# VectorE's transposes joined into whole or half groups, and more single products split in two parts

## The diff under test

A group's transposes are issued as pieces: single chunks in row 0 of the first layer, whole groups in rows 1 to 8 and in the second run, halves in rows 9 to 15. A piece waits until all of its chunks have landed. FAR_AHEAD goes from 20 to 16 units. In the first layer columns 11, 13 and 15 are split whole from rows 8, 3 and 3 on, where it was row 12 for all; in the second run column 13 is split whole for rows under 6 and column 11 for rows under 2. The features of those columns are split on GpSimd earlier to match.

```diff
@@ -26,7 +26,7 @@
 NHI = 3
 NROOM = 7
 TURN_AHEAD = 12
-FAR_AHEAD = 20
+FAR_AHEAD = 16
 HI_AHEAD = 5
 LO_AHEAD = 4
 ALONE_AHEAD = 4
@@ -34,7 +34,9 @@
 DENSE_AT = 11
 RELU_AT = 14
 TAIL = 16
-HALF_FROM, ALL_FROM = 3, 12
+
+HALF_FROM = 3
+ALL_FROM = {11: 8, 13: 3, 15: 3}
 LN_EPS = 1e-5
 OUT_EPS = 1e-4
 ROOT_START = 1597463007.0
@@ -50,14 +52,27 @@
         self.n, self.job, self.second, self.r, self.cols, self.first = n, job, second, r, cols, first
         self.units = UT * len(cols)
-
-def split_second(c, t):
-    return c > NB // 2 and c % 2 == 1 and (t < 2 or c == NB - 1)
+    def pieces(self):
+
+
+        size = 1 if not self.second and self.r == 0 else UT if self.second or self.r <= UPPER_TO else 2
+        return [(t, t + size) for t in range(0, UT, size)]
+
+    def piece(self, t):
+        return [(a, b) for a, b in self.pieces() if a <= t < b][0]
+
+
+def split_second(r, c, t):
+
+
+    if c < NB // 2 or c % 2 == 0:
+        return False
+    return t < 2 or c == 15 or c == 13 and r < 6 or c == 11 and r < 2
 def split_to(r, c):
-    return 0 if c % 2 == 0 or r < HALF_FROM else UT // 2 if r < ALL_FROM else UT
+    return 0 if c % 2 == 0 or r < HALF_FROM else UT // 2 if r < ALL_FROM.get(c, NB) else UT
 class Unit:
@@ -67,8 +82,7 @@
         self.both = not group.second and c < group.r
-
-        self.split = self.both or (split_second(c, t) if group.second else t < split_to(group.r, c))
+        self.split = self.both or (split_second(group.r, c, t) if group.second else t < split_to(group.r, c))
 def spread(a, b):
@@ -167,10 +181,11 @@
     ahead = {}
-    for r in (HALF_FROM, ALL_FROM):
+    for r in sorted({HALF_FROM, *ALL_FROM.values()}):
         done = {unit.c: unit.u for unit in units if unit.group.job == r - 1}
         ahead[r - 1] = [(c, split_to(r - 1, c), split_to(r, c), done[c])
-                        for c in sorted(done, key=lambda c: done[c]) if c > r - 1 and c % 2]
+                        for c in sorted(done, key=lambda c: done[c])
+                        if c > r - 1 and split_to(r - 1, c) < split_to(r, c)]
     n_ahead, count = {}, 0
     for r in sorted(ahead):
         for c, a, b, _ in ahead[r]:
@@ -186,7 +201,8 @@
     upper = [0, 1, 2, 7, 8]
     rest = None
     in_order = [3, 4, 5, 0, 1, 2, 6]
-    place, before, landed, held = [], [], [], {}
+    place, before, held = [], [], {}
+    landed, in_buffer, turns_to = {}, {}, []
     for g in groups:
         if g.n == n_first:
             in_order[3:6] = sorted(range(NBUF), key=lambda k: held[k][-1].n)
@@ -198,7 +214,10 @@
         before.append(held[k][-1] if k in held else None)
         held.setdefault(k, []).append(g)
         place.append(k)
-        landed.append(64 * len(held[k]))
+        for a, b in g.pieces():
+            in_buffer[k, b - 1] = in_buffer.get((k, b - 1), 0) + 64 * (b - a)
+            landed[g.n, a] = in_buffer[k, b - 1]
+        turns_to.append((turns_to[-1] if turns_to else 0) + len(g.pieces()))
     def taken_over(g):
@@ -221,13 +240,13 @@
         at = max(at + 5, free_at(g)) if taken_over(g) else max(at, free_at(g))
         loads_at.setdefault(at, []).append(g)
-    chunk_at = {}
+    turn_at = {}
     at = -FAR_AHEAD
     for g in groups:
         far = g.second or g.r <= UPPER_TO
-        for t in range(UT):
-            at = max(at, g.first - (FAR_AHEAD if far else TURN_AHEAD) + t * len(g.cols))
-            chunk_at.setdefault(at, []).append((g, t))
+        for a, b in g.pieces():
+            at = max(at, g.first - (FAR_AHEAD if far else TURN_AHEAD) + a * len(g.cols))
+            turn_at.setdefault(at, []).append((g, a, b))
     a_chunks = adj.rearrange("(S w b t i) (C q k) -> S b t C q i w k",
                              w=4, b=4, t=UT, i=Q, q=4, k=B)
@@ -409,11 +428,13 @@
             wide_k = len(g.cols) * P
             at = (g.cols[0] % 4) * P
             for t in range(UT):
+
+                last = g.piece(t)[1] - 1
                 for q in (2 * half, 2 * half + 1):
                     dst = buffer[q * Q:(q + 1) * Q, t * 4 * wide_k:(t + 1) * 4 * wide_k]
                     src = a_chunks[g.r // 4, g.r % 4, t, g.cols[0] // 4, q]
                     queue.dma_start(dst.rearrange("p (w k) -> p w k", w=4),
-                                    src[:, :, at:at + wide_k]).then_inc(chunk_loaded[k][t], 16)
+                                    src[:, :, at:at + wide_k]).then_inc(chunk_loaded[k][last], 16)
         def load_x(queue, g, half):
             for c in g.cols:
@@ -464,7 +485,7 @@
                         pe.wait_ge(z_ready, z_order.index(c) + 1 if c < NB - 1 else NB)
                 if not unit.split:
                     if t % 2 == 0:
-                        pe.wait_ge(turned, UT * (g.n + 1))
+                        pe.wait_ge(turned, turns_to[g.n])
                     product(dst, x_full[:, c, t, :], unit_of(room(g), unit), start=start
                             ).then_inc(mul_done, 1)
                     return
@@ -514,7 +535,7 @@
         def _(act):
             def high(unit):
                 pair = split_at[unit.u]
-                act.wait_ge(turned, UT * (unit.group.n + 1))
+                act.wait_ge(turned, turns_to[unit.group.n])
                 if hi_free[pair]:
                     act.wait_ge(mul_done, hi_free[pair])
                 nc.scalar.activation(high_of(pair), pair_of(room(unit.group), unit), ACT.Copy
@@ -575,10 +596,10 @@
         @block.vector
         def _(dve):
-            def turn(g, t):
+            def turn(g, a, b):
                 size = Q * g.units * 4
-                dve.wait_ge(chunk_loaded[place[g.n]][t], landed[g.n])
-                chunk = room(g)[:, t * size:(t + 1) * size]
+                dve.wait_ge(chunk_loaded[place[g.n]][b - 1], landed[g.n, a])
+                chunk = room(g)[:, a * size:b * size]
                 nc.vector.transpose(chunk, chunk).then_inc(turned, 1)
             def low(unit):
@@ -622,8 +643,8 @@
                                          ).then_inc(inv_done, 1)
             for u in range(-FAR_AHEAD, NU + TAIL):
-                for g, t in chunk_at.get(u, []):
-                    turn(g, t)
+                for g, a, b in turn_at.get(u, []):
+                    turn(g, a, b)
                 for unit in lo_at.get(u, []):
                     low(unit)
                 if u == 30:
```

## The computation

```python
def _L0(X, A, w, W_agg):
    agg = relu((A @ X) @ W_agg)
    s = sigmoid(w)[:, None]
    return s * agg + (1.0 - s) * X

def _L1(features, adj, weight):
    adj_norm = adj / sum(adj, axis=1, keepdims=True)
    return relu(adj_norm @ (features @ weight)) + 1e-4

x = layernorm(x + _L0(x, adj, w, W_agg))
x = layernorm(x + _L1(x, adj, weight))
```

## The kernel as it stood

| | |
|---|---|
| median of 3 runs | 1656.33 us (1655.79 to 1658.52) |
| profiled execution | 1654.16 us, span 1652.4 us |
| PE (TensorE) busy | 1605.0 us, 97% of the span |
| DVE (VectorE) busy | 1373.2 us, 83% |
| ACT (ScalarE) busy | 416.5 us, 25% |
| POOL (GpSimd) busy | 642.4 us, 39% |
| granted TensorE clock | 0.993 of full |
| DMA | 428.90 MB, mean 260 GB/s |

### Profiler output for the unedited kernel

How to read it: one execution, slowest core, us unless ns; L and a number is a source line. 1 busy time by engine, 2 the same in 40 slices (tenths; PEclk the granted TensorE clock), 3 DMA queues, 4 the chain that set the end, 5 groups by cost and what they waited for, 6 DMA issues and landing times.

```text
span 1652.4 us, 18167 instructions
## 1 busy us (share of the span) xinstructions
PE 1605.0 (97%) x5558; PEld 1030.9 (62%) x5558; DVE 1373.2 (83%) x1223; ACT 416.5 (25%) x524; POOL 642.4 (39%) x952
## 2 busy tenths in 40 slices
PE   6899999999999999999999999999899999999996
PEld 2345556666766677777778787887454555555553
DVE  5687788978989878887999888889788898889885
ACT  0001122233232323333343434343111112212221
POOL 2032443152251414313241505039227546755575
PEclk9999999999999999999999999999999999999998
DMA  9999999999999859887787778668999999999980
GB/s 299 318 338 302 283 304 272 263 273 272 254 243 235 213 159 241 230 217 213 203 231 212 210 187 228 187 180 233 322 315 349 316 323 351 304 344 340 314 284 19
DMA packets 475952, 428.90 MB, mean 260 GB/s; under 512 B 54288, under 2 KB 472976, under 8 KB 475856
## 3 DMA queue, kind: packets, MB, share of 16 engines
q1 hardware_dynamic: 235296, 207.85, 45.5%
q10 hardware_dynamic: 235728, 208.05, 44.7%
q0 software_dynamic: 4832, 11.84, 2.1%
HBM read 419.40 MB, written 8.13 MB: 259 GB/s over the span
## 4 chain that ended last, share of the span: by engine, by line
PE 88%; ACTq 4%; DVE 4%; DMA 2%; POOL 1%; ACT 1%; issue 1%; POOLq 0%
PE sums L447 86%; ACTq L415 4%; PE fin L503 2%; DMA in_z_hi<-adj 1%; DVE a_lo L587 1%; DVE in_x_hi L582 1%; DVE a_full L582 1%; DMA a_full<-adj 1%; DVE in_z_hi L582 0%; ACTq L421 0%; ACT a_hi L520 0%; POOL sq L374 0%; DVE x_hi L587 0%; POOL y_out L782 0%; POOL v L393 0%
## 5 line engine op out<-in xcount | busy, mean ns | idle before, releaser
L582 DVE STREAM_TRANSPOSE a_full<-a_full 128x1024 f32<-128x1024 f32 (+1 forms) x520 | 616.2, 1210 | 48.5 <-DMA a_full<-adj 48.2
L447 PE MATMUL sums<-a_full,x_full 128*128 128x512 f32 x940 | 423.7, 598 | 17.2 <-DMA x_full<-x 13.3
L447 PEld LDWEIGHTS sums<-a_full,x_full 128*128 128x128 f32 x940 | 178.9, 192 | 213.9 <-issue 185.2
L587 DVE TENSOR_TENSOR a_lo<-a_full,a_hi 128x1024 fp32r<-128x1024 f32 x180 | 232.2, 1294 | 91.6 <-ACT a_hi L520 91.6
L520 ACT ACTIVATE a_hi<-a_full 128x1024 fp32r<-128x1024 f32 x180 | 185.5, 1054 | 432.6 <-PE sums L447 195.5
L741 POOL DMA_DIRECT2D partial<-part x15 | 9.9, 658 | 556.7 <-ACT part L534 556.7
L447 PE MATMUL sums<-a_lo,x_hi 128*128 128x512 f32 x504 | 201.9, 401 | 1.4 <-DVE a_lo L587 1.4
L447 PE MATMUL sums<-a_lo,z_hi 128*128 128x512 f32 x474 | 189.3, 399 | 1.1 <-DVE a_lo L587 1.1
L447 PE MATMUL sums<-a_hi,z_lo 128*128 128x512 f32 x434 | 189.3, 436 | 0.0
L447 PE MATMUL sums<-a_hi,z_hi 128*128 128x512 f32 x434 | 170.4, 393 | 0.0
L447 PE MATMUL sums<-a_hi,x_lo 128*128 128x512 f32 x362 | 159.8, 441 | 4.1 <-ACT a_hi L520 4.1
(11 more groups left out here) (113 smaller groups left out, 2074.2 us busy)
## 6 DMA issues: line engine op xcount, KB each, us to landing
a_full<-adj SPq DMA_DIRECT2D x1016, 128.0 KB, 5.6
a_full<-adj ACTq DMA_DIRECT2D x1016, 128.0 KB, 6.4
in_z_hi<-adj SPq DMA_DIRECT2D x192, 128.0 KB, 6.6
in_z_hi<-adj ACTq DMA_DIRECT2D x192, 128.0 KB, 7.6
in_z_lo<-adj SPq DMA_DIRECT2D x184, 128.0 KB, 6.8
in_z_lo<-adj ACTq DMA_DIRECT2D x184, 128.0 KB, 7.7
in_x_hi<-adj SPq DMA_DIRECT2D x144, 128.0 KB, 8.8
in_x_hi<-adj ACTq DMA_DIRECT2D x144, 128.0 KB, 9.2
```

The source lines that it names most:

```text
L447: return nc.tensor.matmul(dst, left, right, start=start, stop=False, skip_group_check=True)
L582: nc.vector.transpose(chunk, chunk).then_inc(turned, 1)
L587: nc.vector.tensor_tensor(pair_of(room(unit.group, low=True), unit), pair_of(room(unit.group), unit), high_of(pair).bitcast(F32), ALU.subtract
```

## Timing with the edit

The edit cost 0.71% of the run time.

The changed kernel takes 1668.91 us (1667.87 to 1669.16) against 1656.7 us of the kernel before on the same chip: ratio 1.0071, 95% interval 1.0056 to 1.0086. It is 12.2 us slower. The profiled execution spans 1667.2 us, 14.8 us more than before.

The account below looks back on a forecast made before the run. TensorE was taken to bound the kernel, busy 1605 of 1652.4 us. From 1656.3 us, 9.3 saved by splits and 2 charged for late low parts and load-bound first rows gave 1649 us, range 1643 to 1657.

Parts of the forecast that it names:

- TensorE sets the end: Whole kernel: TensorE is busy 1605 of 1652.4 us, so only what it runs or newly waits for moves the time.
- 30 pairs save 0.31 us each, 9.3 us: TensorE: 22 newly split pairs in the first layer and 8 in the second take 1.40 us instead of 1.71 each.
- VectorE becomes 29 us lighter: VectorE: joined transposes save 68 us, added subtractions cost 39; off the path, it only buys room for the splits.
- the 130 ns for each joined instruction: VectorE transposes: joining two saves about 130 ns, from 1222 ns for 1024 elements and 676 for 512.
- where I had 68: VectorE transposes: 136 groups lose three instructions each and 56 lose two, 520 x 0.13 = 68 us saved.
- as forecast (39): VectorE: the new splits add 30 more subtractions of 1.29 us, 39 us.
- A low part behind a whole turn is 3.3 us later: VectorE queue: issued six to eight units ahead, it mostly comes in time; 2 us charged together with load-bound first rows.
- The strongest other way: Late low parts behind whole turns leak 0.1 us in each of 136 groups, 13.6 us: 1661 us; slower overall had 0.10.
- First rows bound by loads: Where loads bind the first rows, the turn ends some 3 us later once or twice; within the 2 us charge.

## Looking back

### Why the prediction was wrong

The main cause of the 12.2 us is that joined turns hold VectorE's queue, and low parts that stand behind them reach TensorE late. With the joined turns and their lead of 16 units alone, and no new split, the kernel took 1665.04 us against 1655.6, 9.4 us more, although VectorE had 21.1 us less to do. With the whole change and only the order swapped, so that a low part goes ahead of a turn in the same slot, it took 1659.95 us against 1655.91: 8.2 of the 12.2 us come back with no work taken away. The low parts took as long as before the swap (1344 ns in their largest group), so it is not their length that made them late. TensorE idled for up to 6.4 us for a low part, while VectorE waited 2.94 us for a load and turned a group for 4.45 us. The Trainium skill, in "PSUM — Partial Sum Buffer", section "Engine vs sequencer instructions", says of ScalarE, VectorE and GpSimd that their queues are strict FIFO. The trace agrees: the low part started at 1164.70 us, as that turn ended.

Point by point:

- **TensorE sets the end, and 30 pairs save 0.31 us each, 9.3 us.** The pace is right: there are 60 matmul records more, five passes in 1.17 us and four unsplit records in 1.71 us, as before. That all of it reaches the end is wrong. With the new splits alone, single-chunk turns and a lead of 20 units, the kernel was 1.9 us faster, not 9.3 (1653.66 against 1655.6).
- **VectorE becomes 29 us lighter.** Wrong; it became 14.8 us busier. The term that failed is the 130 ns for each joined instruction, taken from the lengths of single records, 1222 and 676 ns. Four transposes in a row took 4.58 us in the trace before and one whole turn 4.43, so joining saved 0.15 us in three instructions, 50 ns each: successive records overlap. With the joined turns alone VectorE's busy time fell by 21.1 us where I had 68; that is net of low parts that became longer (a mean of 1345 ns instead of 1293). With the new splits alone it rose by 39.5 us, as forecast (39).
- **A low part behind a whole turn is 3.3 us later, but is issued 5 to 7 us ahead, so 2 us cover it.** This is the step that failed. It took the low part's own lead as free slack, although VectorE is busy for 83% of the span, and a whole turn can start with a wait for its load. The kernel ended 9.3 + 12.2 = 21.5 us above what the gain alone would have given, where I had charged 2. Of these, 9.4 come with the joined turns alone and 4.7 only when joined turns and new splits meet; the other 7.4 the new splits lose without any joined turn, and for that I had charged nothing.
- **The strongest other way.** The case in which leaks from late low parts outweigh the gain was named, with 13.6 us of leaks and 1661 us. That mechanism is what happened. The 14.1 us that come with the joined turns are near its 13.6, but that is luck, as they do not leak evenly at 136 groups.
- **Where the leaks are.** In rows 3 to 8 they lie at the new pairs of columns 11, 13 and 15 that stand behind a whole turn in the same slot: the stretch takes 395.2 us before, 397.7 with the change, 394.2 with the low part first, 392.8 with the new splits alone. In row 15, which has no new pair, half turns make them, whose hold I did not price at all: 96.4 us before, 102.2 with the change, 96.2 with single chunks in rows 9 to 15 and all else kept, 95.2 with halves but the low part first. The wait of 6.4 us there is not the loss by itself: with single chunks one of 5.1 us stays at the same turn, and TensorE's waits in row 15 are 5.8 us in all, with 6.6 before and 10.3 with the change.
- **The lead.** Raising it back from 16 to 20 units made the change worse, 1695.69 us: the whole turn then stands ahead of a low part in the groups that feed both layers. A lead of 16 with single chunks everywhere was not tried, so what the shorter lead does alone is not known.
- **First rows bound by loads.** Rows 0 to 2 took 192.2 us against 191.4. With the joined turns alone they took 191.2, so no run shows a clear cost there.

What stays open: rows 9 to 14 lose about 5 us (2.1 us longer with 2.8 due as gain) with the change, and about as much with the new splits alone, with the joined turns alone, and with single chunks in rows 9 to 15. As either part alone loses that much, taking out one of them could not show the cause. In the second run the change lost 2.9 us where 2.5 were due as gain; with the new splits alone it lost 2.0, so most of that comes with the splits. How half turns put row 15 behind is open too.

### What to carry to other kernels

On an in-order engine that feeds the critical one, price an instruction by the longest time for which it can hold what stands behind it, the wait at its head included, and not by the busy time that joining saves. If long and short work share such a queue, look at which slots they share: putting the short, urgent part first gave back 8.2 us here on balance, with nothing taken away. Measure the saving of joining instructions from the starts of a back-to-back run of them, since their recorded lengths overlap.

### What the hardware showed that I had not expected

- Transposes of 128x1024 that follow one another start about 1.13 us apart although each is recorded as 1222 ns long, so four in a row cost 4.58 us and one of 128x4096 4.43.
- Low parts (a subtraction of two operands in SBUF) become longer when GpSimd works at the same time. Sorting the records by whether a GpSimd tensor operation or copy overlaps them: before, 207 without one are at most 1.23 us long, mean 1.20, and 156 with one have a mean of 1.42; after, 231 and 162 with means of 1.21 and 1.54. Transposes of 1024 elements do not become longer (1222 and 1217 ns). The Trainium skill, "SBUF — State Buffer", section "Who interferes with whom", says that a VectorE instruction with two SBUF inputs contends with a GpSimd instruction that reads SBUF; the trace agrees. In the grouped order the low parts collided harder: with the joined turns alone their mean rose from 1293 to 1345 ns, though there were no more of them. Why the grouping does that was not tried.
- After the wait of 6.4 us in row 15 TensorE's single passes started 0.43 us apart for some 3 us, against 0.234 before it, with a granted clock of 0.50 from 1163 to 1169 us. That wait cost more than its length: eight passes, 0.2 us more each.
